# Attention shifts brought into the query tile by transfers instead of by TensorE

### What is the reference?

```python
h = layernorm(x) * (1 + ca) + sa
q, k = rope(h @ Wq.T + bq), rope(h @ Wk.T + bk)      # 2048 rows, 16 heads of 8
v = h @ Wv.T + bv
scores = einsum('bhnd,bhmd->bhnm', q, k) / sqrt(8)
attn = softmax(scores, axis=-1)                      # exp(score - row maximum) / sum
x = x + ga * (einsum('bhnm,bhmd->bhnd', attn, v) @ Wo.T + bo)
h = layernorm(x) * (1 + cb) + sb
x = x + gb * moe(h)                                  # 8 experts, top 2 chosen
```

### Which lines change?

From the second unit on, VectorE reduces the maxima twice (once as float32, once rounded to float32r in `HILO`), GpSimd subtracts the two to get a low part, VectorE transposes `HILO` in blocks of 32 x 32, and four transfers carry the rows into `QP`: two values for each head. The fills of those units take every fourth query instead of 128 in a row, so that the transposed values lie in query order. The first unit keeps the old way. The shift item, with its products, its two copies and the filler product behind it, is gone from the steps of all units.

```diff
-K_SCORE = PROD + SHIFT_PARTS
+K_FIRST = PROD + SHIFT_PARTS
+K_SCORE = PROD + 3
+BLOCK = 32
...
 def item_at(v, s):
     c, r = behind(v)
-    if s == SHIFT_STEP and v + 1 < UNITS:
-        return "shift", v + 1
...
+            def load_shift(w):
+
+                sp.wait_ge(turned, w)
+                for a in range(2):
+                    for part in range(2):
+                        r = HALF * a + PROD + 1 + part
+                        sp.dma_start(QP[r:r + 1, w % NP, :].bitcast(F32).rearrange("x (b n) -> x b n", n=P),
+                                     TURNED[2 * part + a:P:BLOCK, w % 2, :]).then_inc(shift_in[w % 2], 16)
...
+            load_shift(1)
             for v in range(1, UNITS):
...
+                if v + 1 < UNITS:
+                    load_shift(v + 1)
...
-                    mm = nc.tensor.matmul(MB[:, 2 * (f % 2) + a, :], QP[at, p, t * P:(t + 1) * P],
+                    queries = QP[at, p, t * P:(t + 1) * P] if w == 0 else QP[at, p, t:CW:TPC]
+                    mm = nc.tensor.matmul(MB[:, 2 * (f % 2) + a, :], queries,
                                           keys(p)[at, n * CW:(n + 1) * CW], start=True, stop=True)
...
-                at = slice(HALF * a, HALF * a + K_SCORE)
-                if s == 0 and j == 0:
+                at = slice(HALF * a, HALF * a + (K_SCORE if v else K_FIRST))
+                if v == 0 and s == 0 and j == 0:
                     pe.wait_ge(ring_taken, ring.place["shift", v] + 1)
-                    pe.wait_ge(odd_shift, v + 1)
+                    pe.wait_ge(odd_shift, 1)
+                elif s == 0 and j == 0:
+                    pe.wait_ge(shift_in[v % 2], 64 * ((v + 1) // 2))
...
             def negmax(w):
...
+                if w >= 1:
+                    if w == 1:
+                        dve.wait_ge(hilo_cleared, 1)
+                    if w >= 3:
+                        dve.wait_ge(turned, w - 2)
+                    nc.vector.tensor_reduce(HILO[:, w % 2, :, 0:2].rearrange("p t a -> p a t"), TOPS[:, w % 2, :, :, :], AX.X, ALU.max,
+                                            negate=True).then_inc(max_hi, 1)
+
+            def turn(w):
+
+                dve.wait_ge(max_hi, w)
+                dve.wait_ge(max_lo, w)
+                if w >= 3:
+                    dve.wait_ge(shift_in[w % 2], 64 * ((w - 1) // 2))
+                nc.vector.transpose(TURNED[:, w % 2, :].rearrange("p (r t) -> p t r", t=TPC),
+                                    HILO[:, w % 2, :, :].bitcast(F32)).then_inc(turned, 1)
...
                 for i in range(FILLS):
-                    if i == 2 * SHIFT_STEP:
-                        odd_shift_out(v + 1)
                     f = FILLS * (v + 1) + i + 2 * LEAD
                     if f < FILLS * UNITS:
                         top_of(f)
                         if (f + 1) % FILLS == 0:
                             negmax(f // FILLS)
+                    if i == FILLS - 2 * LEAD:
+                        turn(v + 1)
...
+            def low_part(w):
+
+                pool.wait_ge(negmax_done, w + 1)
+                pool.wait_ge(max_hi, w)
+                nc.gpsimd.tensor_tensor(HILO[:, w % 2, :, 2:4].rearrange("p t a -> p a t"),
+                                        NEGMAX[:, w % 2, :].rearrange("p (a t) -> p a t", a=2),
+                                        HILO[:, w % 2, :, 0:2].bitcast(F32).rearrange("p t a -> p a t"), ALU.subtract).then_inc(max_lo, 1)
```

More of the change, by code:

```diff
@@ L137, in add @@
         self.order.append(key)
-SHIFT_STEP = 7
 def build(nc, x, weights, rope, fills, w_up, w_down, out):
@@ L188, in build @@
         IDB = sb("IDB", [P, P], BF16)
+        HILO = sb("HILO", [P, 2, TPC, BLOCK], F32R)
+        TURNED = sb("TURNED", [P, 2, TPC * BLOCK])
         TOPS = sb("TOPS", [P, 2, 2, TPC, NCH])
@@ L192, in build @@
         NEGMAX = sb("NEGMAX", [P, 2, 2 * TPC])
-        REST = sb("REST", [P, 2, 2, 2 * TPC])
-        SHIFT = sb("SHIFT", [P, 2, TPC, 2, HALF], BF16)
+        REST = sb("REST", [P, 2, 2 * TPC])
+        SHIFT = sb("SHIFT", [P, TPC, 2, HALF], BF16)
         ZERO = sb("ZERO", [P, 2 * TPC])
@@ L255, in build @@
             sem, ("max_full", "max_taken", "negmax_done", "split_op", "shift_split"))
-        odd_shift = sem("odd_shift")
+        odd_shift, hilo_cleared, max_hi, max_lo, turned = map(sem, ("odd_shift", "hilo_cleared", "max_hi", "max_lo", "turned"))
+        shift_in = [sem(f"shift_in{n}") for n in range(2)]
         ring_full, ring_taken, pv_step, sums_out, sums_saved = map(
@@ L584, in keep_awake @@
             def keep_awake(products):
-                zeros = SHIFT[:, :, :, :, :].rearrange("p s t a r -> p (s t a r)")
+                zeros = SHIFT[:, :, :, :].rearrange("p t a r -> p (t a r)")
                 for _ in range(products):
@@ L661, in score, with shift_rows @@
                                  start=True, stop=True).then_inc(ring_full, 1)
[L663 to L669, removed]
+            def shift_rows():
+                pe.wait_ge(shift_split, 1)
+                pe.wait_ge(ident_b, 1)
+                pe.wait_ge(q_biased, 2 * (PROJ - DVE_PROJ))
+                bank = bank_free(("shift", 0))
                 for t in range(TPC):
-                    mm = nc.tensor.matmul(bank[:, t * P:(t + 1) * P], SHIFT[:, w % 2, t, :, :].rearrange("p a r -> p (a r)"),
+                    mm = nc.tensor.matmul(bank[:, t * P:(t + 1) * P], SHIFT[:, t, :, :].rearrange("p a r -> p (a r)"),
                                           IDB[:, :], start=True, stop=True)
@@ L744, in item @@
             def item(name, n):
-                if name == "shift":
-                    shift_rows(n)
                 if name == "wo":
@@ L817, in _ @@
             fold_expert(2)
-            shift_rows(0)
+            shift_rows()
             fill(18)
@@ L984, in full, with shift_out @@
                 return EB[:, ring.bank[key], :]
[L986 to L990, removed]
+            def shift_out():
+                bank = full(("shift", 0))
+                act.wait_ge(max_full, FILLS)
+                nc.scalar.copy(QP[PROD:PROD + SHIFT_PARTS, 0, :], bank[PROD:PROD + SHIFT_PARTS, :]).then_inc(ring_taken, 1)
             act.wait_ge(pick_cleared, 1)
@@ L1021, in _ @@
             add_bias(5)
+            picked(4)
             hi(5)
-            picked(4)
             add_bias(6)
@@ L1067, in item @@
             def item(name, n):
-                if name == "shift":
-                    shift_out(n)
                 if name == "wo":
@@ L1099, in step @@
                     route_exp(c)
-            shift_out(0)
+            shift_out()
             expert_out(0)
@@ L1152, in normalised @@
                                             ALU.subtract, ALU.mult).then_inc(xn_done, 1)
-            nc.vector.memset(SHIFT[:, :, :, :, :], 0.0).then_inc(shift_cleared, 1)
+            nc.vector.memset(SHIFT[:, :, :, :], 0.0).then_inc(shift_cleared, 1)
             nc.vector.memset(PICK[:, :, :].bitcast(F32), 0.0).then_inc(pick_cleared, 1)
             nc.vector.memset(QP[:, 1:NP, :].bitcast(F32), 0.0).then_inc(q_cleared, 1)
+            nc.vector.memset(HILO[:, :, :, :].bitcast(F32), 0.0).then_inc(hilo_cleared, 1)
             statistics(0)
@@ L1234, in negmax, with odd_shift_out @@
                 if w >= 2:
-                    dve.wait_ge(shift_split, w - 1)
+                    dve.wait_ge(max_lo, w - 2) if w > 2 else dve.wait_ge(shift_split, 1)
                 nc.vector.tensor_reduce(NEGMAX[:, w % 2, :], TOPS[:, w % 2, :, :, :].rearrange("p a t n -> p (a t) n"), AX.X, ALU.max,
                                         negate=True).then_inc(negmax_done, 1)
-            def odd_shift_out(w):
+                if w >= 1:
[12 more added lines that the diff above has]
+                                    HILO[:, w % 2, :, :].bitcast(F32)).then_inc(turned, 1)
+            def odd_shift_out():
                 at = slice(HALF + PROD, HALF + PROD + SHIFT_PARTS)
-                dve.wait_ge(ring_full, ring.place["shift", w] + 1)
-                nc.vector.tensor_copy(QP[at, w % NP, :], EB[at, ring.bank["shift", w], :]).then_inc(odd_shift, 1)
+                dve.wait_ge(ring_full, ring.place["shift", 0] + 1)
+                nc.vector.tensor_copy(QP[at, 0, :], EB[at, ring.bank["shift", 0], :]).then_inc(odd_shift, 1)
             def few_recips(c):
@@ L1326, in _ @@
                 if f == FILLS + 1:
-                    odd_shift_out(0)
+                    odd_shift_out()
             for v in range(UNITS - 1):
@@ L1462, in rotate, with split @@
                 nc.gpsimd.tensor_tensor(T_COS[i], T_COS[i], T_SIN[i], ALU.add).then_inc(pool_rope, 1)
[L1464 to L1473, removed]
+            def split():
+                pool.wait_ge(negmax_done, 1)
+                part = [SHIFT[:, :, :, PROD + k].rearrange("p t a -> p a t") for k in range(SHIFT_PARTS)]
+                negmax = NEGMAX[:, 0, :].rearrange("p (a t) -> p a t", a=2)
```

(15 more changed lines are left out.)

### Where does the old version spend its time?

The page is one execution under the profiler, slowest core; times in us unless marked ns, Lnnn a source line. Parts: engine busy times, 40 slices in busy tenths (PEclk is TensorE's granted clock), DMA queues, the critical chain, the costliest instruction groups (busy, mean ns, idle before and its releaser), DMA issues.

```text
span 801.0 us, 12802 instructions
## 1 busy us (share of the span) xinstructions
PE 776.7 (97%) x4774; PEld 306.6 (38%) x4774; DVE 682.9 (85%) x810; ACT 608.1 (76%) x1196; POOL 138.3 (17%) x257
## 2 busy tenths in 40 slices
PE   8889999999999999999999999999999999999987
PEld 4453333333333333334433333334433333333443
DVE  8869999999999899897799899897799989899236
ACT  5438888888888788786688788786688878788752
POOL 5561111000001112013011112004011111104012
PEclk9999999999999999999999999999999999999998
DMA  9624400000002000010001000020001000010020
GB/s 348 243 70 124 134 21 21 20 21 20 20 21 58 15 18 17 20 73 21 20 26 56 19 20 21 20 74 21 12 23 50 28 14 14 14 46 35 13 61 14
DMA packets 16995, 37.78 MB, mean 47 GB/s; under 512 B 3486, under 2 KB 3870, under 8 KB 15774
## 3 DMA queue, kind: packets, MB, share of 16 engines
q1 hardware_dynamic: 16502, 35.85, 13.3%
q10 hardware_dynamic: 432, 1.13, 0.4%
HBM read 23.47 MB, written 13.62 MB: 46 GB/s over the span
## 4 chain that ended last, share of the span: by engine, by line
PE 82%; DVE 13%; issue 1%; POOL 1%; ACT 1%; DMA 1%; DVEq 0%; ACTq 0%; POOLq 0%
PE EB L660 29%; PE XB L686 28%; PE MB L639 16%; DVE TOPS L1229 8%; PE EB L620 2%; PE EB L726 2%; PE EB L671 1%; PE MB L739 1%; PE EB L512 1%; PE XB L561 1%; POOL MBC L1460 1%; DMA XG<-x 1%; DVE XG L1391 1%; DVE PR L1186 1%; DVE QP L1242 0%
## 5 line engine op out<-in xcount | busy, mean ns | idle before, releaser
L1229 DVE TENSOR_REDUCE TOPS<-MB 128x2 f32<-128x1024 f32 x512 | 605.1, 1220 | 79.5 <-PE MB L639 77.2
L1030 ACT ACTIVATE PR<-EB 128x512 f32<-128x512 f32 x1024 | 535.0, 601 | 101.4 <-PE EB L660 98.1
L686 PE MATMUL XB<-PR,VV 128*16 128x512 f32 x2048 | 269.2, 597 | 0.7 <-ACT PR L1030 0.7
L660 PE MATMUL EB<-QP,KR 36*128 36x512 f32 x768 | 234.7, 477 | 0.5 <-ACT PR L1030 0.3
L660 PEld LDWEIGHTS EB<-QP,KR 36*128 36x128 f32 x768 | 100.1, 183 | 189.1 <-ACT PR L1030 179.4
L639 PE MATMUL MB<-KR,QP 33*128 33x512 f32 x768 | 142.4, 431 | 2.5 <-DVE TOPS L1229 1.9
L1475 POOL TENSOR_TENSOR SHIFT<-NEGMAX,ZERO 128x8 bf16<-128x8 f32 x32 | 7.4, 232 | 577.1 <-DVE NEGMAX L1236 577.1
L639 PEld LDWEIGHTS MB<-KR,QP 33*128 33x128 f32 x768 | 72.6, 185 | 50.7 <-DVE TOPS L1229 48.7
L660 PE MATMUL EB<-QP,K 36*128 36x512 f32 x256 | 78.8, 473 | 0.0
L660 PEld LDWEIGHTS EB<-QP,K 36*128 36x128 f32 x256 | 34.7, 184 | 65.2 <-ACT PR L1030 63.7
L686 PEld LDWEIGHTS XB<-PR,VV 128*16 128x16 f32 x2048 | 33.4, 94 | 63.5 <-ACT PR L1030 40.5
(11 more groups left out here) (187 smaller groups left out, 366.9 us busy)
## 6 DMA issues: line engine op xcount, KB each, us to landing
attn_sums<-AS SPq DMA_DIRECT2D x31, 256.0 KB
QP<-q_parts SPq DMA_DIRECT2D x124, 32.0 KB
KR<-k_parts SPq DMA_DIRECT2D x24, 128.0 KB
MBC<-masks SPq DMA_DIRECT2D x3, 1024.0 KB, 4.8
EARLY<-rope SPq DMA_DIRECT2D x4, 512.0 KB, 9.1
EARLY<-w_up SPq DMA_DIRECT2D x1, 2048.0 KB, 13.7
EARLY<-w_down SPq DMA_DIRECT2D x1, 2048.0 KB, 18.6
k_parts<-PART SPq DMA_DIRECT2D x4, 512.0 KB, 4.4
```

The lines of the kernel that those rows point to most:

```text
L660: nc.tensor.matmul(bank, keys(v % NP)[at, tile * P:(tile + 1) * P], QP[at, v % NP, :], start=True, stop=True).then_inc(ring_full, 1)
L686: mm = nc.tensor.matmul(XB[32 * j:32 * j + VW, :], VV[:, q, 2 * s + e, col:col + VW], PR[:, s % 2, j, :], start=(s == 0), stop=(s == STEPS ...
L1030: nc.scalar.activation(PR[:, s % 2, j, :], bank, ACT.Exp, scale=SCALE).then_inc(ring_taken, 1)
L1229: nc.vector.tensor_reduce(TOPS[:, w % 2, :, t, n], MB[:, 2 * (f % 2):2 * (f % 2) + 2, :], AX.X, ALU.max).then_inc(max_taken, 1)
```

### How long did it take before?

| what | value |
|---|---|
| time, median of 3 runs | 802.98 us (802.57 to 803.06) |
| time of the profiled execution | 802.89 us |
| its span | 801.0 us |
| PE busy | 776.7 us (97%) |
| DVE busy | 682.9 us (85%) |
| ACT busy | 608.1 us (76%) |
| chain that ended last | PE 82%, DVE 13% |
| weight loads of the maxima products (L639) | 185 ns each |
| reductions of the fills (L1229) | 512, mean 1220 ns |
| last reduction of a unit's maxima (L1236) | 32, median 186 ns |
| copies of shift rows on ACT (L990) and DVE (L1242) | 32 each, mean 577 and 696 ns |
| in one unit: L1236 starts at / first score product of the next unit starts at | 334.42 us / 339.59 us |

### Did it help?

Slower: a run takes 13.3% more time than it did.

| | before | after |
|---|---|---|
| time | 802.8 us (median of 4) | 909.5, 909.7, 912.5 and 962.9 us: median 911.1, without the last 909.7 |
| ratio | | 1.1333, 95% interval 1.1308 to 1.1357, slower |
| mean granted clock of TensorE | 0.994 | 0.825, 0.827 and 0.820; 0.757 in the one of 962.9 us |
| PE busy | 776.7 us | 862.8 us |
| DVE busy | 682.9 us | 668.6 us |

The profile is of the execution of 909.7 us.

What follows compares the result with a forecast made beforehand. TensorE was taken to set the pace where the change acts. From 803 us, 20.5 us gain came off, 3 us for units limited by VectorE and 6 us of waits were added: about 791 us, range 781 to 814.

Steps and rivals of the forecast that it cites:

- The change takes both out: Step with the shift item: four transposing products (0.40 us) and filler (0.39 us), partly hidden, cost 0.66 us in 31 units.
- A wait of about 0.2 us in a unit: Start of the next unit: new path of 4.5 us leaves no margin, so TensorE waits, 6 us in all.
- 20.5 us at best: Gain on TensorE from dropping transposing products and filler: 31 x 0.66 us.
- the sum has 2.5: Transfer part of the 4.5 us path: 3 x 0.32 us to issue plus 1.5 us for the wait.
- VectorE comes out even: VectorE per unit: loses a 0.70 us copy, gains a 0.19 us reduction and a transpose estimated at 0.3 us.
- The routes to slower that were named: Unhidden weight loads of the maxima products (817 us) or later transfers (31 us more); slower overall had chance 0.30.
- loads of every fourth column that are no longer hidden: Maxima products: weight loads take twice 185 ns, costing 0.1 us in each of 256 steps; 817 us.
- transfers that land 1 us later: Shift transfers landing in 2.5 us instead: 31 us more, ending just over the old time.

### Why was the prediction wrong?

The prediction was 791 us, range 781 to 814; the kernel took 909.7 us (911.1 with the slowest of its four executions in the median). **The main cause is the clock of TensorE.** It fell from 2.4 to 1.2 GHz while TensorE stood idle for 17.3 us, waiting for the first transfers of shift values, and it stayed at 1.2 GHz to 389 us with TensorE fully busy. A step took 4.04 us there instead of 2.59. With filler products through the same wait, which leave the wait and the late transfers as they are and keep the clock, the kernel took 808.2 us: the clock is worth about 102 of the 107 us. The prediction has no term for it.

- **"The change takes both out": the transposing products and the filler cost 0.66 us a unit, so taking them out is pure gain.** This is the step that failed. The sum counted them as time alone. The kernel before with an added wait of 16.0 us in the same place took 829.8 us: its clock fell too, and was back within a unit of the wait's end, 1.2 us behind the four transposing products. These are full-size products (a stationary operand of 128 rows by 128 columns); so is the filler, and the function that issues it is called `keep_clock`. The changed kernel has no such product between its wait and 387.9 us (the others have 33 or 35 rows, or 16 columns), and its clock rose when eight of them ran. Sixteen fillers put behind the wait brought it back within their 6.6 us, and the kernel took 815.0 us. With the first transfers early in the queue and two fillers in each unit it rose in one execution only behind the fifth pair, and times from 810.9 to 913.8 us were seen: such work ahead of or during each rise is shown, how much of it makes a rise sure is not.
- **"A wait of about 0.2 us in a unit".** For a later unit this was near: in the kernel with fillers through the wait the load of the third unit's first score product waits 0.34 us for its transfers (rows below), and with early transfers and eight fillers the gap there was 0.84 us. For the first transferred unit it was wrong by 17 us: the queue's order was not read. The prediction reckoned each transfer from the moment its data are ready, and the first four stood behind the loads of the last keys. The diff shows it (the first issue stands ahead of the loop, behind all loads). But moving them alone gave 897.3 us: 1.35 us of idle time was left and the clock fell as well. Getting rid of the wait is worth about 12 us, keeping the clock about 102.
- **The size of the gain, "20.5 us at best", 791 in all.** With the clock kept in the steady units the changed work was worth 8 to 11 us: 795.5 and 792.7 us beside 803.9, in the two executions without a long fall of the kernel with early transfers and eight fillers. A plain unit took 148.60 - 127.57 = 21.03 us between the stores of its sums, before 21.40. The 0.66 us became 0.37. In the step behind a unit's start TensorE waits 0.35 us for a reduction that is late; in the kernel with fillers through the wait such waits came to 12.7 us in 31 places, before to 2.9 us in 9. The four transfers take 2.22 us to issue, 0.56 each where 0.32 was reckoned, and from the first issue to the load that waits for them 3.3 us passed where the sum has 2.5.
- **"VectorE comes out even"** held: of the copies, 22.3 us in all, one of 32 is left, and transposes of 13.0 us and second reductions of 5.5 us came in. A transpose took 0.41 us where 0.3 was estimated.
- **The routes to slower that were named** weren't it. For loads of every fourth column that are no longer hidden it had 817 us. With those tiles alone the kernel before took 803.8 us, as without them. The load grew to 308 ns, and hides. For transfers that land 1 us later it had 31 us more and "just over the old time"; its own sum gives 791 + 31 = 822 us, 19 us over. Both lie outside the range up to 814. The Trainium skill, page "SBUF — State Buffer", section "Door 1: The DMA port swizzle", states that an access which crosses to a new 16-byte line pays a penalty; a step of four float32 values crosses with each, and the 308 ns beside 185 agree.

```profile
113.18 2.22 SPq L453 DMA_DIRECT2D QP<-TURNED  x4
...
116.50 0.18 PEld L679 LDWEIGHTS EB<-QP,KR 35*128 35x128 f32 x1 [0.34 <-DMA QP<-TURNED]
```

**The trace of before could have warned.** Its page shows a clock of 9 tenths or more in each slice of 20 us but the last; finer stretches show a short fall in the first unit. TensorE waits there for 2.98 us, then works on products of 128*128 among others, and the clock is low from about 43.3 to 46.4 us. First rows of its timeline (start us, us), then two stretches (length, busy time of PE, PEld, DVE, ACT and POOL, clock, share of DMA, GB/s):

```profile
42.73 0.73 PE L639 MATMUL MB<-K,QP 33*128 33x512 f32 x4 [2.98 <-ACT K L955]
43.39 2.08 PE L512 MATMUL EB<-HT,W 128*128 128x512 f32 x2
45.26 1.77 PE L561 MATMUL XB<-EARLY 128*128 128x128 f32 x8
```

```profile
44.00:46.00 2.00, 2.00 (x6) 1.07 (x5) 1.63 (x2) 0.49 (x1) 0.00 (x0) 0.50 0.16 49
47.00:50.00 3.00, 3.00 (x13) 1.21 (x12) 2.46 (x3) 0.35 (x1) 2.92 (x3) 1.00 0.00 0
```

In the changed kernel the clock fell to 1.2 GHz about 3 us into the idle time of 17.3 us. The Trainium skill, page "TensorE: Matmul & The Clock Gate", section "HAM oscillation — how this bites in real kernels", says that waits for DMA make the engine throttle again, and the rows agree. The Trainium skill, same page, section "What's actually happening", lets activity of the engine release the throttle. With TensorE busy for 24.00 of 24 us in 107 to 131 and in 203 to 227 us and the clock at 0.50, the measurement differs. By that rule the clock would have come back soon after the wait, and the time would have been near the 815 us of the kernel with fillers behind it. The measurement decides: 909.7 us.

**What stays open.** What starts a fall. It followed idle times of 15.9 to 17.3 us in each trace that had one without fillers, and one of 1.35 and one of 1.48 us too; but a gap of 0.84 us did nothing, and two of four executions with the first gap filled fell somewhere (912.3 and 885.7 us; these left no trace). Chance has a share, as one place shows. In the six traces with the new transfers a gap of 1.25 to 1.29 us ends at 48.7 to 49.0 us, ahead of the first unit's transposing products. In two of them the clock held, in four it fell within 1.5 us of its end and stayed low for 3 to 14 us, with products of 128*128 running most of that time. The same stretch of the changed kernel and of the one with early transfers and eight fillers:

```profile
48.00:54.00 6.00, 5.14 (x34) 3.88 (x35) 4.25 (x5) 2.04 (x5) 5.46 (x7) 1.00 0.14 41
48.00:54.00 6.00, 5.34 (x23) 4.08 (x24) 3.49 (x4) 1.16 (x2) 5.37 (x7) 0.57 0.07 16
```

So the gain of 8 to 11 us is no clean figure either: the execution of 795.5 us ran at half clock from 49 to 59 us. That the transposing products alone would end a fall in a kernel with the new transfers wasn't tried, and why they did so at their first turn where four pairs of fillers did not isn't known. So the low clock as the cause of the loss is shown, and so is that full-size work can end it; what begins a fall, and how soon such work ends it, is not settled.

### What carries over to other kernels?

Before short full-size products are taken out of work that otherwise uses 33 to 36 rows or 16 columns, ask what else brings TensorE's clock back after an idle gap; here a wait of 16 to 17 us cost 26 us with 0.66 us a unit of work that looked like overhead, and 107 us without it. Where a transfer replaces work on an engine, find its place in the issuing queue for the first unit as well as the steady one. And read the granted clock by stretch before explaining any long span: a fully busy engine at half clock looks like a bottleneck in its own right.

### What did the runs show of the hardware that was not expected?

- A fully busy TensorE at 1.2 GHz: from 93.2 to 387.9 us of the changed kernel score, maxima and weighing products, with stationary operands of 35*128, 33*128 and 128*16, and no rise.
- Sixteen fillers (128*128, 512 columns each) took 6.6 us from the low clock, and it was at 1.00 behind them; it was so behind 8 products of 128*128 by 128 in float32 (1.82 us in the changed kernel), and from 1.2 us behind 4 of 128*128 by 128 in bf16 in the kernel before with a wait. Behind two fillers a unit it was not, four times in a row, and in the first unit of the kernel with sixteen fillers it came back only after some 14 us with 40 products of 128*128 by 128.
- The clock can fall behind a gap of 1.3 us, or not, at the same place of nearly the same program (four of six traces).
- Executions of one kernel can differ by over 100 us: 792.7 us at a mean clock of 0.997 and 912.3 us at 0.808 with early transfers and eight fillers.
- A weight load of 128 columns in float32 took 308 ns with every fourth column and 185 ns with columns in a row.
- A transpose of 128 x 128 float32 values in blocks of 32 x 32 took 0.41 us on VectorE.
- Four transfers of four pieces each to one partition took 2.22 us to issue, 0.56 us apiece, where one short transfer of the kernel before (`reciprocals`) took 0.32 us.
